# Transposing the gated retention with the DMA engines in place of TensorE, for chunks 0 to 13

## The edit

For chunks 0 to 13 the eight transposes on TensorE and the copy on ScalarE are replaced by one transposing DMA per chunk from `retn` to `gatedT`, issued on ScalarE's queue at the places where ScalarE made the copy. It waits for the gated halves, for the transposing DMA of the chunk before, and for the `wo` that reads the half of `gatedT` it overwrites. `wo` waits for the DMA (`gx`), and so does VectorE before it writes a half of `retn` again. Chunks 14 and 15 keep the transposes and the copy.

```diff
--- before.py
+++ after.py
@@ -453,7 +453,7 @@
                 b = bank("x2", (c, hf))
                 e.wait_ge(*bank_free("x2", (c, hf)))
                 if hf == 0:
-                    e.wait_ge(*m.at("gT", c))
+                    e.wait_ge(*m.at("gT" if c >= 14 else "gx", c))
                 if c == 0 and hf == 0:
                     e.wait_ge(*m.at("ring_used", 15))
                 for dk in range(8):
@@ -548,10 +548,7 @@
                 c0, c1 = 2 * g, 2 * g + 1
                 for s in range(20):
 
-                    if s == 6 and g >= 1:
-                        e.wait_ge(*m.at("gT", c0 - 2))
-                        gated_transposes(c0 - 1)
-                    elif s == 8 and g == 1:
+                    if s == 8 and g == 1:
                         e.wait_ge(*m.at("ring_used", 7))
                         for hf in range(2):
                             e.wait_ge(*m.at("retn", (c0 - 1, hf)))
@@ -573,7 +570,7 @@
                             e.wait_ge(*m.at("hT", ("ln1", 0, 0)))
                             e.wait_ge(*m.at("hT0_high"))
                         else:
-                            e.wait_ge(*m.at("gT", c0 - 1))
+                            e.wait_ge(*m.at("hT", ("ln1", g, 1)))
                         if g == 5:
                             e.wait_ge(*m.at("misc_done"))
                         e.wait_ge(*m.at("k", (g, 3)))
@@ -603,9 +600,8 @@
                         retention(c1)
                     elif s == 18 and g + 1 < NG:
                         kv(c1)
-                    elif s == 19:
-                        ln = ("ln1", g + 1) if g + 1 < NG else ("ln2", 0)
-                        e.wait_ge(*m.at("hT", ln + (1,)))
+                    elif s == 19 and g + 1 == NG:
+                        e.wait_ge(*m.at("hT", ("ln2", 0, 1)))
                         gated_transposes(c0)
 
                     if s < 4:
@@ -732,10 +728,20 @@
                     e.activation(Sbf[:, bi * 512:(bi + 1) * 512], Sst[:, bi * 512:(bi + 1) * 512],
                                  AF.Copy).then_inc(*m.up("sbf", (c, bi)))
 
+            def gated_xbar(c):
+                p = c % 2
+                e.wait_ge(*m.at("gated", (c, 1)))
+                if c >= 1:
+                    e.wait_ge(*m.at("gx", c - 1))
+                if c >= 2:
+                    e.wait_ge(*m.at("wo_mm", (c - 2, 1)))
+                e.dma_start_transpose(
+                    gatedT[:, p * 1024:(p + 1) * 1024].rearrange("p (b r) -> p b r", r=128),
+                    retn[:, p * 1024:(p + 1) * 1024]).then_inc(*m.up("gx", c, 16))
+
             def gated_evac(c):
                 e.wait_ge(*m.at("gt_mm", c))
-                if c >= 2:
-                    e.wait_ge(*m.at("wo_mm", (c - 2, 1)))
+                e.wait_ge(*m.at("wo_mm", (c - 2, 1)))
                 e.activation(gatedT[:, (c % 2) * 1024:(c % 2 + 1) * 1024], trb[:, :], AF.Copy
                              ).then_inc(*m.up("gT", c))
 
@@ -761,7 +767,7 @@
                         state_cast(c0 - 1)
                     elif 4 <= s < 8:
                         if s == 6 and g >= 1:
-                            gated_evac(c0 - 1)
+                            gated_xbar(c0 - 1)
                         k_evac(g, s - 4)
                     elif s == 8:
                         v_evac(g, 0)
@@ -790,7 +796,10 @@
                     elif s == 17:
                         hT(nxt[0], nxt[1], 1)
                     elif s == 19:
-                        gated_evac(c0)
+                        if g + 1 < NG:
+                            gated_xbar(c0)
+                        else:
+                            gated_evac(c0)
             for n in range(NSTEP + LAG):
                 tau, f = n // NF, n % NF
                 if n < NSTEP:
@@ -942,7 +951,7 @@
                 p = c % 2
                 e.wait_ge(*m.at("gn_rs", c))
                 if c >= 2:
-                    e.wait_ge(*m.at("gt_mm", c - 2))
+                    e.wait_ge(*m.at("gx", c - 2))
                 for h in range(H):
                     mm = e.tensor_scalar(retn[:, p * 1024 + h * 128:p * 1024 + (h + 1) * 128],
                                          ret[h // 4][:, (h % 4) * 128:(h % 4 + 1) * 128],
```

## The program it belongs to

```python
mod = (_silu(c) @ wmod).reshape(8, 6, 1, -1)          # sa, ca, ga, sb, cb, gb
ga = (2 * (ga >= 0) - 1) * jnp.maximum(jnp.abs(ga), 0.25)   # gb likewise
h = _layernorm(x) * (1 + ca) + sa
# retention, H = 8 heads of DH = 128
q, k, v = h @ Wq, h @ Wk, h @ Wv                      # split into heads
scores = einsum("bhnd,bhmd->bhnm", q, k) / sqrt(DH)
ret = einsum("bhnm,bhmd->bhnd", scores * decay, v)    # causal, gamma_h ** (n - m)
ret = (ret - mean) * rsqrt(var + 1e-6)                # over each head's 128 features
x = x + ga * (silu(h @ W_G) * ret @ W_O)
# feed-forward, d_ff = 4096
h = _layernorm(x) * (1 + cb) + sb
hidden = h @ W1 + b1
imag = w_imag * sin(theta + 0.1 * hidden)
act = relu(hidden + (cos(theta) * w_real + sin(theta) * w_imag) * imag * 0.1)
x = x + gb * (act @ W2 + b2)
```

## The kernel as it stood

| what | value |
|---|---|
| median of 3 executions | 918.77 us (916.15 to 965.99) |
| profiled execution, its own time | 917.64 us |
| its span, slowest core (all cores) | 916.1 us (912.1 to 916.1) |
| TensorE busy | 809.8 us, 88% |
| VectorE busy | 543.4 us, 59% |
| ScalarE busy | 305.7 us, 33% |
| GpSimd busy | 259.6 us, 28% |
| chain that ended last | PE 78%, DMA 10%, DVE 6%, issue 3% |
| DMA queue of ScalarE (q10) | 1296 packets, 0.69 MB |

### Its profile

How to read it: one execution, slowest core, us unless ns; L and a number is a source line. 1 busy time by engine, 2 the same in 40 slices (tenths; PEclk the granted TensorE clock), 3 DMA queues, 4 the chain that set the end, 5 groups by cost and what they waited for, 6 DMA issues and landing times.

```text
span 916.1 us, 17753 instructions; the slowest of 8 cores (912.1 to 916.1 us)
## 1 busy us (share of the span) xinstructions
PE 809.8 (88%) x5846; PEld 551.0 (60%) x5936; DVE 543.4 (59%) x1344; ACT 305.7 (33%) x659; POOL 259.6 (28%) x323
## 2 busy tenths in 40 slices
PE   0366766999999999999969999999999999999996
PEld 0353543767576757575646666666666666666663
DVE  3632579779797466656534745647456474564655
ACT  0012414263535153634232242423433324233321
POOL 1202303263555143357220502305023050130610
PEclk9998979899999899999989999999999999999998
DMA  8999764454441026369980100001000010000101
GB/s 225 237 165 171 152 184 123 123 151 112 116 116 24 2 26 107 55 83 167 171 133 2 47 1 14 36 1 48 1 13 35 1 47 1 13 36 1 47 1 47
DMA packets 28169, 69.48 MB, mean 76 GB/s; under 512 B 4016, under 2 KB 4144, under 8 KB 28080
## 3 DMA queue, kind: packets, MB, share of 16 engines
q0 software_dynamic: 13824, 29.37, 20.6%
q1 hardware_dynamic: 12960, 38.28, 13.6%
q10 hardware_dynamic: 1296, 0.69, 0.3%
HBM read 89.30 MB, written 8.39 MB: 107 GB/s over the span
## 4 chain that ended last, share of the span: by engine, by line
PE 78%; DMA 10%; DVE 6%; issue 3%; POOL 1%; ACT 1%; DVEq 0%; SPq 0%; ACTq 0%; POOLq 0%
PE dense L643 24%; PE ret L662 12%; PE score L662 12%; PE dense L447 10%; PE dense L433 9%; PE dense L460 6%; DMA wk_bf<-L_attn_Wk 3%; DMA wms<-L_wmod 3%; DMA wg_bf<-L_attn_W_G 2%; PE trb L472 1%; DVE osb L1084 1%; DVE lnst L834 1%; PE ret L505 1%; PE ret L509 1%; PE score L490 1%
## 5 line engine op out<-in xcount | busy, mean ns | idle before, releaser
L643 PE MATMUL dense<-h,w1q 128*128 128x256 bf16 x2048 | 265.9, 273 | 7.6 <-DVE tb L1065 7.6
L643 PEld LDWEIGHTS dense<-h,w1q 128*128 128x128 bf16 x2048 | 200.1, 98 | 81.7 <-issue 8.1
L809 ACT ACTIVATE sinb<-dense,betac 128x256 bf16<-128x256 f32 x256 | 121.6, 475 | 305.3 <-PE dense L643 294.2
L1065 DVE SCALAR_TENSOR_TENSOR tb<-sinb,acol,dense 128x256 f32<-128x256 bf16 x256 | 122.1, 477 | 167.9 <-ACT sinb L809 167.8
L662 PE MATMUL score<-w2q,actb 128*128 128x512 bf16 x477 | 146.1, 379 | 10.2 <-DVE osb L1084 6.3
L662 PE MATMUL ret<-w2q,actb 128*128 128x512 bf16 x489 | 147.8, 380 | 1.2
L1071 DVE TENSOR_SCALAR actb<-tb,b1c 128x256 bf16<-128x256 f32 x256 | 111.2, 434 | 28.6 <-DVE tb L1065 1.4
L414 POOL TENSOR_TENSOR osb<-osb,gbb 128x512 f32<-128x512 f32 x28 | 35.5, 1266 | 308.3 <-DVE osb L1084 306.3
L662 PEld LDWEIGHTS ret<-w2q,actb 128*128 128x128 bf16 x512 | 50.2, 98 | 59.5 <-issue 0.6
L460 PE MATMUL dense<-wo_bf,gatedT 128*128 128x512 bf16 x248 | 60.6, 387 | 7.6 <-DVE wo_bf L867 7.2
L447 PE MATMUL dense<-wg_bf,h 128*128 128x512 bf16 x248 | 61.4, 387 | 3.9 <-DMA wg_bf<-L_attn_W_G 3.5
(11 more groups left out here) (117 smaller groups left out, 894.1 us busy)
## 6 DMA issues: line engine op xcount, KB each, us to landing
ring<-L_wmod SPq DMA_DIRECT2D x32, 512.0 KB, 5.3
wms<-L_wmod SPq DMA_DIRECT2D x16, 512.0 KB, 10.6
w1q<-L_ffn_W POOLq DMA_DIRECT2D x32, 256.0 KB, 11.2
w2q<-L_ffn_W POOLq DMA_DIRECT2D x32, 256.0 KB, 18.4
OUT<-osb SPq DMA_DIRECT2D x32, 256.0 KB, 2.0
xbf<-L_attn_X POOLq DMA_DIRECT2D x16, 256.0 KB, 8.7
ring<-L_attn_W_O SPq DMA_DIRECT2D x8, 512.0 KB, 5.3
wq_bf<-L_attn_Wq POOLq DMA_DIRECT2D x4, 512.0 KB, 12.2
```

What stands on the lines that cost most here:

```text
L643: mm = e.matmul(b[:, 0:256], w1q[f // 8][:, dk * 1024 + (f % 8) * 128: dk * 1024 + (f % 8 + 1) * 128], h2[tau % 2][:, dk * 256:(dk + 1) * ...
L809: e.activation(sinb[:, (n % 4) * 256:(n % 4 + 1) * 256], bank("t", n)[:, 0:256], AF.Sin, bias=betac[:, f:f + 1], scale=0.1).then_inc(*m.up ...
L1065: e.scalar_tensor_tensor(t_, sinb[:, (n % 4) * 256:(n % 4 + 1) * 256], acol[:, f:f + 1], bank("t", n)[:, 0:256], ALU.mult, ALU.add).then_i ...
```

## Expected

TensorE was taken to bound the middle groups, busy 38.79 of 39.00 us. From 918.8 us, 5.4 us came off for 12 blocks of 0.45 us and 1 us was added for contention: about 914 us, range 909 to 927 us.

## Timing with the edit

The edit hardly moved the run time (-0.37%).

| | before | after |
|---|---|---|
| median of 7 executions | 918.51 us | 914.75 us |
| profiled execution, its own time | 917.64 us | 913.12 us |
| spans of the eight cores | 912.1 to 916.1 us | 907.8 to 911.5 us |
| TensorE busy | 809.8 us | 801.2 us |
| ScalarE busy | 305.7 us | 293.5 us |

The ratio of the times is 0.9963, with a 95% interval of 0.9948 to 0.9979. That is 3.4 us less (918.51 x 0.0037), between 1.9 and 4.8 us. The executions compared are undisturbed ones, and where a core of an experiment shows a mean granted clock near 0.95 and not 0.975, it is left out of the medians over cores.

The account below looks back on a forecast made before the run.

Parts of the forecast that it names:

- the price of a block: Middle groups, TensorE: a chunk's eight transposes cost 0.45 us, from their start to the next dense product's, not the row's 0.61.
- the number of places that pay in full: Of 14 blocks taken from TensorE, 12 at 0.45 us each were to shorten the time, 5.4 us; chunks 0 and 1 nothing.
- ScalarE's copies are worth nothing: ScalarE loses 14 copies, but it isn't the bound, so this was to gain nothing.
- Chunks 0 and 1 gain nothing: Stretch 90 to 168 us: TensorE is busy 55.72 of 78.00 us and the chain goes through the ring's loads; no gain.
- contention takes 0 to 3 us, 1 us in the sum: Stretch 90 to 168 us: new transfers share the DMA engines with the ring's loads; loss 0 to 3 us, summed as 1.
- a DMA share of 0.64: Stretch 90 to 168 us: the DMA engines' share beside the ring's loads, from which a loss of 0 to 3 us was estimated.
- A transfer may take 19 us to land before a group loses: First chunk's transfer: ScalarE waits for it about 13 us later, then some 6 us remain before TensorE is held up.
- a second chunk, for which the prediction allowed 26 us: A second chunk's transfer, issued at about 358.3 us, is read by the output product at 384.9 us, 26 us later.
- The strongest way to the other side: Transfers land after 25 us; ScalarE holds TensorE up 6 us in 7 groups: about 955 us; slower by over 2%: 0.16.

## Review

### Why the prediction was right, and where a size was off

It said 914 us, 4.8 us less than before, with 909 to 927 as its range; measured were 914.75 us and a ratio of 0.9963, which is 3.4 us less. The direction and the range hold, and so does the price of a block; that the terms add up so close to the total is in part luck, as the next paragraph shows.

**The main cause of the outcome.** TensorE sets the pace of groups 2 to 7, and a chunk's eight transposes had cost it 0.45 us of its sequence each time. Without them a group takes 40.06 us where it took 40.95. On cores whose clock stayed at its upper level in group 5 the six groups took 248.7 us where they took 252.8: 4.1 us for eleven blocks, against 4.95 by the price. In the mean of all cores they became 5.9 us shorter, because the clock's fall in group 5 cost less than before (0.7 us in the mean, and 2.5 before). Nobody forecast that 1.8 us, and why it came isn't shown. Group 1 gave back half: from its first q product to that of group 2 it takes 68.5 us in the mean of the cores, where it took 65.6, because the transposing transfers run beside the loads of the ring that group 1 waits for. In these traces group 1 also happened to start 1.6 us sooner, so that group 2 started only 1.3 us later than before (172.6 against 171.3 us); a mean of 104.1 to 106.1 us for the start of group 1 over nine traces says that this is spread.

**The price of a block.** The prediction took the distance between starts, 0.45 us, and not the 0.61 us of the row of eight transposes. The 0.89 us of a middle group for two blocks bears it out; by 0.61 it would have been 1.22. What it had too high is the number of places that pay in full: in group 5 TensorE's wait for VectorE grew from 1.3 to 1.8 us, and only one of two blocks was gained.

**ScalarE's copies are worth nothing.** ScalarE's busy time fell by 12.2 us, and no group became shorter at the same clock by more than TensorE's blocks. The step holds.

**Chunks 0 and 1 gain nothing, and contention takes 0 to 3 us, 1 us in the sum.** The first half holds: from group 1's first q product to the start of that wait TensorE takes 15.3 us in the mean before and 15.4 after, though a block is gone from there. The second was the term mis-sized. In group 1 the wait before the product over `acc_ga` rose from 8.1 to 11.9 us, and the group became 2.9 us longer in the mean, 3.5 in the median. That is the top of the range or over it, and not 1 us. The prediction looked at a DMA share of 0.64, the average of 78 us; in the 11 us in which TensorE waits for the ring it was 0.68 to 0.95 over the cores already in the kernel before, and an extra transfer there goes straight onto the path. With chunk 1's transfer alone issued about 23 us later the wait was 9.8 us and group 1's median 66.7 us, 2.4 us less than in the changed kernel; the mean span of its cores was 908.5 us, against 910.3. With the kernel before and two unread copies of the same bytes in pieces of 256 bytes, the wait rose from 7.6 to 10.0 us on the same chip. So traffic on the DMA engines is shown as a cause. The transposing transfer is worse than a copy of its bytes: with chunk 1 back on TensorE and an unread transposing transfer beside it the wait was 10.9 us, with an unread plain copy 9.7, with neither 9.1 (the last two are within each other's spread).

**What isn't settled** is the last part of the 3.8 us. With chunk 1's transfer taken away the wait was 9.1 us, on a chip for which no trace of the kernel before is on record; the two traces of that kernel have 8.1 and 7.6. The rest may be chunk 0's transfer, or the chip. A kernel without both transfers and the changed kernel once more, on one chip, would tell; both were planned, and there is no result of either.

**A transfer may take 19 us to land before a group loses.** In quiet stretches it lands after 3.0 us, and the limit was never reached where it counted. The longest were those of chunk 13, a second chunk, for which the prediction allowed 26 us, issued at 395.1 us on the slowest core in the middle of the loads of `w1q` and `w2q`: 18.4 to 20.7 us over the cores. Its output product starts at about 420 us, 25 us after the issue, so it came in time with about 5 us to spare there. Of the first chunks', to which the 19 us apply, the longest was that of chunk 10, 10.2 to 12.9 us over the cores. The Trainium skill gives 1309 ns for one 128x128 block by DMA transpose ("VectorE: DVE Perf Modes", the three transpose paths); eight in a row would be an estimated 10.5 us by that page. The trace has 3.0 us for all eight where the engines are free, so the page's figure isn't to be multiplied here. The Trainium skill also says that a transpose next to ordinary DMAs "needs nothing" ("DMA: Bandwidth & Descriptors", the list of rules at its end). That row is about which transfers must be kept apart for the data to come out right; in time a transpose beside other transfers isn't free, as the wait of 11.9 us for 8.1 shows.

**The strongest way to the other side** was a transfer that lands after 25 us in every group, for 955 us. It didn't come: the median landing is 4.9 us.

### What to carry to other kernels

Work taken from the engine that sets the pace is worth the distance between starts in its sequence, times the places where that engine is really full. Before it is handed to the DMA engines, read their busy share in the stretch in which something waits for a load, not over the whole stage: a transfer where it is 0.68 to 0.95 went onto the path, and the same transfer at a quiet place lands in 3.0 us and costs nothing that shows. Compare stretches between cores at the same clock before putting a gain down to the change: here 1.8 of 5.9 us were the clock's. Where a few of many pieces lie in such a stretch, leave those on the old path or issue them later.

### What the runs showed of the hardware

**A clock that falls on some cores only.** In group 5 TensorE makes 32 products of one column in float32 (line 536). On six of the eight cores of the kernel before, the granted clock fell there; groups 2 to 7 took 256.1 us on these and 252.8 on the other two. Stretch 300 to 305 us, core 0 and then core 1:

```profile
300.00:305.00 5.00, 5.00 (x25) 4.07 (x25) 0.00 (x0) 0.00 (x0) 0.37 (x1) 0.50 0.00 0
```

```profile
300.00:305.00 5.00, 4.61 (x37) 3.42 (x36) 0.97 (x2) 0.00 (x0) 0.00 (x0) 1.00 0.00 0
```

A clock of 0.50 is the lower level, 1.2 GHz, and 1.00 the upper one, 2.4 GHz. The sixteen q products that follow take 3.58 us on core 0 and 1.91 on core 1 (timelines of TensorE):

```profile
297.31 4.68 PE L536 MATMUL score<-ones_f_sb,acc_scb 128*128 128x1 f32 x32
301.85 3.58 PE L433 MATMUL dense<-h,wq_bf 128*128 128x256 bf16 x16
```

```profile
296.61 3.63 PE L536 MATMUL score<-ones_f_sb,acc_scb 128*128 128x1 f32 x32
300.10 1.91 PE L433 MATMUL dense<-h,wq_bf 128*128 128x256 bf16 x16
```

In the changed kernel the same stretch shows a fall of less length, on three of the eight cores (core 1):

```profile
300.00:305.00 5.00, 5.00 (x27) 3.19 (x25) 0.69 (x1) 0.00 (x0) 0.00 (x0) 0.66 0.00 0
```

Group 5 takes 52.2 us there with the fall and 48.9 without it before; after, 50.2 and 48.5. Over the four traces of kernels that keep all transposes on TensorE it is 52.2 us on 16 of 32 cores and 50.8 on one; over the five traces with chunks 2 to 13 on the DMA engines it is 50.2 us on 17 of 34 undisturbed cores, and never more. So the cost of the fall goes with the change, and 3.3 us, as much as the whole result, hang on what a core's clock does in one place. Why some cores have it and others not, and why it is shorter after, was not found. Between cores without it the change is worth 4.1 us in groups 2 to 7 (252.8 against 248.7).

**A transposing transfer in company.** The same 256 KB land after 3.0 us alone, after 9.6 to 11.5 us beside the ring's loads of 512 KB, and after 18.4 to 20.7 us beside the feed-forward weights. A plain copy of these bytes beside the ring's loads took 4.7 to 6.6 us. The instruction that issues the transposing transfer holds ScalarE's queue for 1.23 to 2.1 us, against 0.47 and 0.53 us in the two runs with a plain copy in rows of 2 KB.
